# Windowed attention on one core: the output projection one step later, and whole float32 products for the last tiles

### What does this kernel compute?

```python
q = split(rmsnorm(x_tokens, gamma_q) @ Wq.T)          # 8 batches x 512 tokens, D = 256, 16 heads
kn = rmsnorm(ctx, gamma_kv)                           # the first 64 rows of ctx
k, v = split(kn @ Wk.T), split(kn @ Wv.T)
mask = abs(ctx_pos - ctx_index_per_token) <= 1        # three context rows for each token
w = square(relu(q @ k.T / sqrt(hd))) * mask
out = (w / maximum(w.sum(-1), 1e-6)) @ v
return x_tokens + out @ Wo.T
```

### What was edited?

From step 5 on, the output projection is that of pair g-3 and stands ahead of the query of pair g+1. The steps of ScalarE, VectorE and GpSimd are put in a matching order. The five dummy products after the loop are gone. For the last three pairs (six tiles) the attention is copied whole in float32 into `aT_last` (memory of `xT`), with no low half, and multiplied with a float32 copy of Wo, loaded into memory of `c_rows` in step 7.

```diff
+LATER = 5
+        wo_last = c_rows[...][:, 0:KC * D].rearrange("p (k n) -> p k n", k=KC)
+        aT_last = xT
+        prior_banks = (a_ps, k_ps[:, 0, :])
...
 # SyncE
+                    if g == 7:
+                        sp.wait_ge(squares_summed, 2)
+                        sp.dma_start(wo_last, wo).then_inc(wo_last_here, 16)
...
 # GpSimd
+                for g in range(LATER, NP - 1):
+                    weigh(g - 1)
+                    residual(g - 3)
+                    if g + 2 < NP:
+                        columns_low(g + 2)
...
 # ScalarE
+                def attention_whole():
+                    act.wait_ge(pair_aT, NP - 2)
+                    act.wait_ge(cols_split, NP)
+                    nc.scalar.activation(aT_last[:, 1]..., a_ps[:, :], ACT.Copy).then_inc(tail_copied, 1)
...
+                for g in range(LATER, NP):
+                    values_copy(g, 0)
+                    if g + 2 < NP:
+                        columns_high(g + 2)
+                    if g < NP - 1:
+                        attention_high(g - 2)
                         values_copy(g, 1)
+                    else:
+                        attention_whole()
+                    square_tokens(g, 0)
+                    square_tokens(g, 1)
+                    if g == LATER + 1:
+                        context_high(len(GROUPS) - 1)
+                    copy_out(g - 3)
                     if g % 2 == 1 and g // 2 + 1 < B:
                         make_onehot(g // 2 + 1)
...
                     if g + 1 < NP:
                         query_copy(g + 1)
+                    rectify(g)
...
+                attention_whole_prior(0)
+                attention_whole_prior(1)
                 copy_out(NP - 3)
-                attention_high_last(1)
-                attention_high_last(0)
+                attention_whole_last(1)
+                attention_whole_last(0)
...
 # VectorE, last step
-                attention_low(NP - 3)
                 sums(NP - 1)
                 bound(NP - 1)
                 invert(NP - 1)
                 normalize(NP - 1)
                 weigh_last()
-                attention_low(NP - 2, kv_ps)
-                attention_low_last(1)
-                attention_low_last(0)
...
 # TensorE
+                def project_whole(to, g, s):
+                    for k in range(KC):
+                        last = nc.tensor.matmul(to, aT_last[:, g % 2, s, k, :], wo_last[:, k, :], start=(k == 0), stop=(k == KC - 1))
+                    return last
...
                     keys(g, 1)
                     values(g, 1)
+                    if g >= LATER:
+                        project_out(g - 3)
                     if g % 2 == 1 and g // 2 + 1 < B:
                         spread(g // 2 + 1)
                     if g + 1 < NP:
...
-                    if g < NP - 1:
+                    if g < LATER - 1:
                         project_out(g - 2)
...
-                keep_warm(5, kv_ps)
-                transpose_prior()
-                project_out(NP - 3)
+                pe.wait_ge(wo_last_here, 16)
+                pe.wait_ge(tail_copied, 1)
+                pe.wait_ge(pair_copied, NP - 3)
+                for s in range(2):
+                    last = project_whole(o_ps[:, s * D:(s + 1) * D], NP - 3, s)
+                last.then_inc(pair_o, 1)
+                pe.wait_ge(tile_prod, NT)
+                for s in range(2):
+                    pe.wait_ge(*((prior_wv, 1) if s == 0 else (pair_wv, NP - 1)))
+                    transpose_tile(prior_banks[s][:, 0:D], 0, s).then_inc(tail_aT, 1)
+                for s in range(2):
+                    pe.wait_ge(tail_copied, 2 + s)
+                    last = project_whole(kv_ps[:, s * D:(s + 1) * D], NP - 2, s)
+                last.then_inc(pair_o, 1)
                 for s in (1, 0):
-                    pe.wait_ge(tile_prod, NT)
                     pe.wait_ge(last_wv[s], 1)
-                    transpose_tile(k_ps[:, s, 0:D], 1, s).then_inc(last_aT[s], 1)
-                project_out(NP - 2)
+                    transpose_tile(k_ps[:, s, D:2 * D], 1, s).then_inc(last_aT[s], 1)
                 for s in (1, 0):
-                    pe.wait_ge(last_asplit[s], 1)
-                    project(last_banks[s][:, 0:D], aT_hl[:, 1, :, s], wo_hl).then_inc(last_o[s], 1)
+                    pe.wait_ge(tail_copied, 5 - s)
+                    project_whole(last_banks[s][:, 0:D], NP - 1, s).then_inc(last_o[s], 1)
```

More of the change, by code:

```diff
@@ L195, in window_attention @@
         first_hl = table[:, B, :, :].rearrange("p j n -> p (j n)").rearrange("p (x j k m) -> p x j k m", x=2, j=WIN, k=KC)
+        wo_last = c_rows[:, :, :].rearrange("p u d -> p (u d)")[:, 0:KC * D].rearrange("p (k n) -> p k n", k=KC)
+        aT_last = xT
         first_cT = cT[:, 0, :].rearrange("p (k r) -> p k r", k=KC)
@@ L338, in window_attention @@
         prior_wv = sem("prior_wv")
+        wo_last_here = sem("wo_last_here")
+        tail_aT = sem("tail_aT")
+        tail_copied = sem("tail_copied")
         last_wv = [sem(f"last_wv{s}") for s in range(2)]
         last_aT = [sem(f"last_aT{s}") for s in range(2)]
-        last_ahigh = [sem(f"last_ahigh{s}") for s in range(2)]
-        last_asplit = [sem(f"last_asplit{s}") for s in range(2)]
         last_o = [sem(f"last_o{s}") for s in range(2)]
@@ L634, in near @@
                 split_wo()
[L635 to L641, removed]
+                for g in range(LATER):
+                    columns_low(g + 2)
+                    if g >= 1:
                         weigh(g - 1)
@@ L644, in near @@
                         residual(g - 3)
+                for g in range(LATER, NP - 1):
+                    weigh(g - 1)
+                    residual(g - 3)
+                    if g + 2 < NP:
+                        columns_low(g + 2)
+                weigh_prior(0).then_inc(prior_wv, 1)
+                weigh_prior(1).then_inc(pair_wv, 1)
+                residual(NP - 4)
                 weigh_last()
@@ L812, in square_tokens, with attention_high @@
                                          accum_out=x_ss[:, g % 2, s:s + 1]).then_inc(x_squared, 1)
-                def attention_high(g, bank=a_ps):
+                def attention_high(g):
                     act.wait_ge(pair_aT, g + 1)
@@ L817, in attention_high, with attention_whole_prior, attention_whole_last @@
                         act.wait_ge(pair_o, g - 1)
-                    nc.scalar.activation(aT_hl[:, g % 2, 0].rearrange("p s k t -> p (s k t)"), bank[:, :],
+                    nc.scalar.activation(aT_hl[:, g % 2, 0].rearrange("p s k t -> p (s k t)"), a_ps[:, :],
                                          ACT.Copy).then_inc(pair_ahigh, 1)
-                def attention_high_last(s):
+                def attention_whole():
+                    act.wait_ge(pair_aT, NP - 2)
+                    act.wait_ge(cols_split, NP)
+                    nc.scalar.activation(aT_last[:, 1].rearrange("p s k t -> p (s k t)"), a_ps[:, :],
+                                         ACT.Copy).then_inc(tail_copied, 1)
+                def attention_whole_prior(s):
+                    act.wait_ge(tail_aT, s + 1)
+                    nc.scalar.activation(aT_last[:, 0, s].rearrange("p k t -> p (k t)"), prior_banks[s][:, 0:D],
+                                         ACT.Copy).then_inc(tail_copied, 1)
+                def attention_whole_last(s):
                     act.wait_ge(last_aT[s], 1)
                     act.wait_ge(pair_o, NP - 2)
-                    nc.scalar.activation(aT_hl[:, 1, 0, s].rearrange("p k t -> p (k t)"), k_ps[:, s, 0:D],
-                                         ACT.Copy).then_inc(last_ahigh[s], 1)
+                    nc.scalar.activation(aT_last[:, 1, s].rearrange("p k t -> p (k t)"), k_ps[:, s, D:2 * D],
+                                         ACT.Copy).then_inc(tail_copied, 1)
                 def copy_out(g):
@@ L896, in near @@
                 rectify(2)
-                for g in range(3, NP):
+                for g in range(3, LATER):
                     copy_out(g - 3)
@@ L904, in near @@
                     attention_high(g - 2)
-                    if g + 1 < NP:
-                        values_copy(g, 1)
+                    values_copy(g, 1)
+                    if g % 2 == 1:
+                        make_onehot(g // 2 + 1)
+                    else:
+                        spread_columns(g // 2 + 1)
+                    query_copy(g + 1)
+                    square_tokens(g, 1)
+                    rectify(g)
+                    u = made_in(g)
+                    if u is not None:
+                        kv_high(u)
+                for g in range(LATER, NP):
[4 more added lines that the diff above has]
+                        attention_high(g - 2)
+                        values_copy(g, 1)
+                    else:
+                        attention_whole()
+                    square_tokens(g, 0)
+                    square_tokens(g, 1)
+                    if g == LATER + 1:
```

(25 more changed lines are left out.)

### Where does the old version spend its time?

The page is one execution under the profiler, slowest core; times in us unless marked ns, Lnnn a source line. Parts: engine busy times, 40 slices in busy tenths (PEclk is TensorE's granted clock), DMA queues, the critical chain, the costliest instruction groups (busy, mean ns, idle before and its releaser), DMA issues.

```text
span 124.2 us, 2776 instructions
## 1 busy us (share of the span) xinstructions
PE 117.3 (94%) x906; PEld 112.2 (90%) x906; DVE 101.4 (82%) x188; ACT 95.5 (77%) x236; POOL 87.8 (71%) x65
## 2 busy tenths in 40 slices
PE   6899999999999999999999999999999999997970
PEld 6699889969999999999999999999999999987860
DVE  3794599898989797979797969797978979899650
ACT  4364989879999979988889789888897989663400
POOL 5006693484829894989898949798989794949800
PEclk9999999999999999999999999999999999999998
DMA  3996332880565688669950665589760202020243
GB/s 62 244 359 204 87 75 71 199 326 24 165 220 173 163 215 317 172 173 210 365 189 18 183 232 163 172 259 278 237 233 32 84 0 84 0 90 0 84 168 104
DMA packets 11093, 19.98 MB, mean 161 GB/s; under 512 B 1584, under 2 KB 2864, under 8 KB 11072
## 3 DMA queue, kind: packets, MB, share of 16 engines
q1 hardware_dynamic: 10752, 19.31, 50.7%
q10 hardware_dynamic: 320, 0.43, 1.3%
HBM read 10.03 MB, written 4.19 MB: 114 GB/s over the span
## 4 chain that ended last, share of the span: by engine, by line
PE 84%; DVE 6%; DMA 3%; issue 2%; ACT 1%; SPq 0%; DVEq 0%; ACTq 0%
PE q_ps L1472 18%; PE o_ps L1472 16%; PE a_ps L1570 14%; PE k_ps L1540 9%; PE v_ps L1540 9%; PE kv_ps L1472 6%; DMA cT<-ctx_cols 3%; PE a_ps L1502 2%; PE kv_ps L1514 1%; PE o_ps L1490 1%; PE k_ps L1570 1%; PE v_ps L1461 1%; PE v_ps L1502 1%; DVE table L1089 1%; PE kv_ps L1502 1%
## 5 line engine op out<-in xcount | busy, mean ns | idle before, releaser
L599 POOL TENSOR_TENSOR wv<-v_sb,w_sb 128x1536 f32<-128x1536 f32 x14 | 39.5, 2823 | 2.4 <-DVE w_sb L1160 1.7
L589 POOL TENSOR_TENSOR xT_hl<-xT,xT_hl 128x512 fp32r<-128x512 f32 x16 | 20.8, 1301 | 24.6 <-ACT xT_hl L769 24.6
L1170 DVE TENSOR_TENSOR prod<-k_ps,q_sb 128x768 f32<-128x768 f32 x32 | 30.6, 956 | 7.9 <-PE k_ps L1540 7.2
L1178 DVE TENSOR_REDUCE score<-prod 128x96 f32<-128x1536 f32 x15 | 26.1, 1743 | 0.0
L1472 PE MATMUL q_ps<-wq_hl,xT_hl 128*128 128x256 f32 x192 | 26.1, 285 | 0.0
L802 ACT ACTIVATE v_sb<-v_ps 128x768 f32<-128x768 f32 x31 | 25.3, 816 | 0.4 <-PE v_ps L1540 0.3
L1472 PEld LDWEIGHTS q_ps<-wq_hl,xT_hl 128*128 128x128 f32 x192 | 24.5, 188 | 0.9 <-issue 0.2
L1472 PE MATMUL o_ps<-wo_hl,aT_hl 128*128 128x256 f32 x180 | 24.3, 284 | 0.0
L1472 PEld LDWEIGHTS o_ps<-wo_hl,aT_hl 128*128 128x128 f32 x180 | 22.6, 190 | 0.2
L1570 PE MATMUL a_ps<-ident,wv 128*128 128x128 f32 x168 | 20.6, 273 | 0.0
L1570 PEld LDWEIGHTS a_ps<-ident,wv 128*128 128x128 f32 x168 | 18.7, 141 | 0.0
(11 more groups left out here) (139 smaller groups left out, 151.3 us busy)
## 6 DMA issues: line engine op xcount, KB each, us to landing
xT<-x_cols SPq DMA_DIRECT2D x16, 256.0 KB, 4.1
x_sb<-x_rows SPq DMA_DIRECT2D x8, 512.0 KB, 5.2
out<-x_sb SPq DMA_DIRECT2D x15, 256.0 KB, 3.1
table<-kv_hi SPq DMA_DIRECT2D x12, 126.0 KB
table<-kv_lo SPq DMA_DIRECT2D x12, 126.0 KB
table<-kv_hi SPq DMA_DIRECT2D x9, 128.0 KB, 2.5
table<-kv_lo SPq DMA_DIRECT2D x9, 128.0 KB, 2.4
cT<-ctx_cols SPq DMA_DIRECT2D x1, 396.0 KB, 7.2
```

The costliest lines, as they stand in the source:

```text
L589: nc.gpsimd.tensor_tensor(xT_hl[:, g % 2, 1].rearrange("p s k t -> p (s k t)"), xT[:, g % 2].rearrange("p s k t -> p (s k t)"), xT_hl[:, g ...
L599: nc.gpsimd.tensor_tensor(wv[:, g % 2, :].rearrange("p (a d) -> p a d", d=HD), v_sb[:, g % 2, :].rearrange("p (a d) -> p a d", d=HD), w_sb ...
L1170: nc.vector.tensor_tensor(prod[:, s, :].rearrange("p (j d) -> p j d", j=WIN), k_win[:, 0:WIN * D].rearrange("p (j d) -> p j d", j=WIN), q_ ...
L1178: nc.vector.tensor_reduce(score[:, g % 2, :], prod[:, :, :].rearrange("p s n -> p (s n)").rearrange("p (a d) -> p a d", d=HD), AX.X, ALU.a ...
```

### What were the times without the change?

| | |
|---|---|
| time, median of 3 runs | 127.04 us (125.64 to 128.19) |
| the profiled execution's own time | 125.98 us |
| its span in the trace | 124.2 us |
| TensorE busy | 117.3 us (94%) |
| VectorE busy | 101.4 us (82%) |
| ScalarE busy | 95.5 us (77%) |
| GpSimd busy | 87.8 us (71%) |
| chain that ended last: TensorE, VectorE, DMA | 84%, 6%, 3% |
| mean granted TensorE clock | 0.997 of full |

### Did it help?

| | before | after |
|---|---|---|
| time, median of 5 runs | 126.5 us (125.64 to 128.19) | 129.91 us (129.24 to 132.63) |
| the profiled execution's own time | 125.98 us | 129.24 us |
| its span | 124.2 us | 127.5 us |
| TensorE busy | 117.3 us | 116.6 us |

What follows compares the result with a forecast made beforehand. TensorE was taken to bound the loop, unchanged to 110.3 us, and then the end: 110.3 + 0.65 + 2.6 + 5.2 = 118.8 us against 120.3; with handovers 1.4 us won, so 125.6 us, range 124.0 to 127.2.

Steps and rivals of the forecast that it cites:

- the steps keep their work and I expect nothing there: Loop, where TensorE sets the pace: the output projection only moves within a step and one step back, so no change.
- the share of time that VectorE, ScalarE and GpSimd had to spare: Loop, 92 to 104 us: VectorE 1.5, ScalarE 1.4, GpSimd 1.7 us spare, while TensorE was busy all 12.00 us.
- The gain of the end: After the loop: end of the sum at 118.8 us against 120.3; with 0.1 to 0.2 us of handovers, 1.4 us won.
- the three whole float32 projections: After the loop: whole float32 products of 256 columns at 0.43 us, a pair 1.73 us, three pairs 5.2 us.
- the wait for the output bank: Right after the loop: TensorE waits about 0.65 us until the output bank has been copied out.
- the transposes: After the loop: two transposed pairs take 2 x 1.31 = 2.6 us on TensorE.
- the last weighting would come 1.4 us earlier: End: last scores begin about 1.4 us earlier; last VectorE weighting ends near 114.4 instead of 115.8 us.
- TensorE is then the limit: End: once the last weighting comes earlier, TensorE's own work bounds the time, up to 118.8 us.
- The way named for the other side: Loop: second keys wait 0.35 us in each of ten steps, about 129 us; slower by over 2% given 0.08.

### Why was the prediction wrong?

The time was forecast at 125.6 us (124.0 to 127.2), 1.4 us below the 127.04 us known then; it came out 2.8% higher (ratio 1.028, interval 1.020 to 1.037; 129.91 against 126.5 us). The main cause is two single stalls in the loop, 2.23 and 2.91 us on TensorE, where the forecast had nothing; with both taken away the ratio is 0.9996.

**The step that failed: "the steps keep their work and I expect nothing there".** TensorE's work was indeed unchanged and TensorE had been busy for all of 12 us in the stretch looked at. But the other engines' programs were reordered too, and each works its list off in order. I gave the share of time that VectorE, ScalarE and GpSimd had to spare, 1.4 to 1.7 us in 12, and did not follow two jobs that stand in one step only: the halves of the last context group and its table copies. Both became stalls:

- In step 6 VectorE subtracts for the last context group between the reciprocal and the last product of pair 5's weights; before, it did so at the end of a step (the diff leaves this part of VectorE's loop out). It stood 2.60 us for a half that ScalarE makes late in its step; TensorE's next query waited for those weights. Cost on TensorE 2.23 us over two steps.
- In step 11 ScalarE stood 2.64 us at the columns of pair 13, with the one-hot matrix behind them, and TensorE waited 2.70 us for it. The columns were issued 4.5 us later than before (85.35 against 80.86 us), behind twelve table copies that fill SyncE's queue. Of this, 1.85 us is the delay that TensorE had already at the query of pair 9. 1.6 us is GpSimd's order: it made the low half of the columns last in its step, SyncE's queue waited for it, and the copies started 5.45 us behind that query and not 3.86 us. The last 1.05 us is the copies' own time in the queue (9.95 against 8.90 us). Cost on TensorE 2.91 us.

That these two are the main cause is shown. With VectorE's subtraction moved to the end of the step and GpSimd's old order, the kernel took 0.9996 of the time before (0.996 to 1.003); with GpSimd's old order alone 1.020 (1.008 to 1.031), the stall of step 6 being left. With the subtraction moved alone the ratio was 1.038 (1.027 to 1.049), so this edit won nothing by itself. The other stall hardly grew (2.79 us), and TensorE came out of it 1.46 us earlier than in the changed kernel; but then it ran for over 3 us at half clock, and the next query began 0.13 us later than there. With SyncE's load of pair 13's columns put ahead of the table copies the stall only went one step on, to the columns of pair 14 (ScalarE waited 3.60 us; median 130.24 us), and with this and the moved subtraction together the ratio was 1.018 (1.004 to 1.032). That GpSimd's order made the load late is shown by putting it back: the copies started 3.74 us behind the query of pair 9, and ScalarE's wait fell to 0.25 us. ScalarE's part in the copies is none: it made their high rows 3.0 to 3.1 us behind that query in the kernel before, in the changed one and with GpSimd's old order.

The Trainium skill (TensorE: Matmul & The Clock Gate, "Architectural detail: the array is 16× 32×32, not 1× 128×128") says: "ACT/DVE are strict FIFO". The trace agrees: ScalarE stood from 86.4 to 89.06 us at the missing columns, while the transposes that it was to copy next were complete by 86.5 us and the values behind them by 87.2 us.

The Trainium skill (Perfetto Trace Analysis, "DMA Instruction — HWDGE (DVE, Sync)") says that an issuing sequencer stays with a DMA until its descriptors have been generated, and that the data movement is not in that time. The trace agrees in that the queue was held by the issuing: three table copies took 2.08 to 2.90 us of it, where one load of columns took 0.33 to 0.61 us (median 0.38 us).

**The gain of the end: right in kind, smaller in size.** Forecast 1.4 us, measured 1.04 us (9.03 against 10.07 us behind the loop). The mis-sized terms are the three whole float32 projections, of which a pair took 1.81 us from its start to the next work (118.55 to 120.36 us), not 1.73, and the wait for the output bank, 0.78 and not 0.65 us. The three projections with what lies between them and the next work took 5.63 us and not 5.2; the transposes took the 2.6 us forecast. That the last weighting would come 1.4 us earlier was near (1.33 us), and that TensorE is then the limit was right.

**The loop's new order also bought something that the forecast left out.** The changed kernel's end put behind the old loop gave a ratio of 0.997 (0.993 to 1.002) where 1.0 us less was expected. TensorE reached the transposes of the last step 1.5 us earlier and waited 0.52 us for GpSimd's weighted values; 0.9 us of the gain went there. In the changed kernel the stretch from the last query to the end of the loop took 5.76 us, as long as before the change (5.71 us); with GpSimd's old order it took 5.74 us, so it is not GpSimd's order that brings this. VectorE's weights, which GpSimd waits for, came 1.77 us ahead of the last query in the changed kernel, and 0.40 us ahead with the old loop.

**The way named for the other side was not the one.** It had the second keys wait for the query's copy in each of ten steps, about 129 us. The time is near that, but by accident: TensorE's list has no such wait, and the six steps without a stall were together 0.39 us shorter than before.

What stays open: whether the changed GpSimd order, with table copies that don't delay the columns, would keep the 1.04 us. With both stalls gone and GpSimd's old order the loop took 1.45 us more than before the change, in small amounts whose cause stays open, and a kernel that has the new order and the columns in time was not run.

### What carries over to other kernels?

When a change reorders every engine's list, follow the rare jobs (here one context group, one burst of table copies) through each list, from what they wait for to what stands behind them; the spare share of an engine says nothing about one wait of 2.6 us in an in-order list. A load that must be in time is as late as what its issue waits for plus all that the issuing queue does ahead of it, so moving the load alone may only pass the stall to the next load. Removing one of two stalls can show nothing, because what it wins can be lost behind the other one, here to a half clock: remove them one by one and together, and compare where each execution stands at the same piece of work.

### What did the runs show of the hardware that I had not expected?

- The clock can fall behind a single wait. With VectorE's subtraction moved alone, TensorE waited 2.79 us for the one-hot matrix and then ran at half clock from about 91.5 to 95 us (granted clock 0.50), and with SyncE's load moved as well it ran at 0.50 from 100 to 102 us, behind a wait of 2.80 us; in the changed kernel a wait of 2.70 us at the same place as the first left the clock at 1.00. The Trainium skill (TensorE: Matmul & The Clock Gate, "What's actually happening") says that the idle engine is throttled to 1.2 GHz; the first two traces agree, the third shows that a wait of nearly the same length need not bring it.
- A table copy of 126 KB held SyncE's queue for about 0.70 us (the median in the changed kernel), nearly twice as long as a load of 256 KB of columns (0.38 us): the issuing time did not follow the bytes.
- A float32 product of 128 columns of weights and 256 moving columns took 0.45 us (1.81 us for four), 3.8 times a product of fp32r halves (1.44 us for twelve in the chain of waits, 0.12 us each); so the whole projection of a pair takes 1.26 times as long as the split one.
